# Later peer tiles, denser operand sums and a fourth accumulator bank in a fused attention and feed-forward kernel

### Which function is being tuned?

```python
xn = layernorm(x)                      # x: (4, 2048, 2048)
# linear attention, 64 heads of 32, relu on q and k
q, k, v = split(xn @ w_qkv.T)
vk  = einsum('bhen,bhdn->bhed', pad_ones(v), relu(k))
out = einsum('bhed,bhdn->bhen', vk, relu(q))
attn = (out[:, :, :-1] / (out[:, :, -1:] + 1e-15)) @ w_proj.T + b_proj
# feed-forward, both weights made ternary in groups of 64
h   = square(relu(xn @ ternary(W_fc).T))      # 2048 -> 8192
ffn = rms_norm(h) @ ternary(W_proj).T         # 8192 -> 2048
y = x + attn + ffn
```

### What does the change do?

Peer tiles start at unit 20 in place of unit 8. The operand sums start at unit 55 in place of 43, and a down-projection unit takes two steps of them in place of one; the copies on ScalarE that belong to steps 2 and 3 come in the unit after the step. The down-projection turns over four PSUM banks, the fourth of which is taken from the peer tiles' means; means and variances share bank 7, and the sums of squares at the end go to banks 0 and 1, with waits that keep the banks apart.

```diff
+def sum_steps(u):
+    steps, highs, left = {}, {}, [(b, i) for b in range(16) for i in range(5)]
+    while left:
+        steps[u] = []
+        for _ in range(1 if u % 16 < 8 else 2):
+            if left and not (left[0][1] == 4 and (left[0][0], 3) in steps[u]):
+                steps[u].append(left.pop(0))
+        for b, i in steps[u]:
+            if i in (2, 3):
+                highs.setdefault(u + 1, []).append((b, i - 2))
+        u += 1
+    return steps, highs
...
-    PEER = [{8 + 4 * i + k: i for i in range(8)} for k in range(5)]
-    BG = {43 + 5 * b + i: (b, i) for b in range(16) for i in range(5)}
+    PEER = [{20 + 4 * i + k: i for i in range(8)} for k in range(5)]
+    BG, SH = sum_steps(55)
...
# GpSimd
                         add_q(n)
-                        if u in BG:
-                            sums(*BG[u], h)
+                        for b, i in BG.get(u, []):
+                            sums(b, i, h)
...
                         accumulate(32 * (u // 16) + 4 * (u % 16 - 8) + k)
-                        if u in BG and k < 2:
-                            sums(*BG[u], k)
+                        if k // 2 < len(BG.get(u, [])):
+                            b, i = BG[u][k // 2]
+                            sums(b, i, k % 2)
...
# TensorE
-                e.matmul(pb[6][:, 0:4], ct[:, 3, :], pmv[:, :, 0], start=True, stop=True).then_inc(s_pa, 1)
+                e.matmul(pb[7][:, 0:4], ct[:, 3, :], pmv[:, :, 0], start=True, stop=True).then_inc(s_pa, 1)
...
-                e.matmul(pb[7][:, 0:4], ct[:, 3, :], psq[:], start=True, stop=True).then_inc(s_pa, 1)
+                e.matmul(pb[7][:, 8:12], ct[:, 3, :], psq[:], start=True, stop=True).then_inc(s_pa, 1)
...
-                if k >= 3:
-                    e.wait_ge(s_dne, k - 2)
+                if k >= 4:
+                    e.wait_ge(s_dne, k - 3)
...
-                    e.matmul(pb[3 + k % 3][:], lhs, hh[:, j, t], start=(j == 0), stop=False)
-                    r = e.matmul(pb[3 + k % 3][:], lhs, hl[:, j, t], start=False, stop=(j == 7))
+                    e.matmul(pb[3 + k % 4][:], lhs, hh[:, j, t], start=(j == 0), stop=False)
+                    r = e.matmul(pb[3 + k % 4][:], lhs, hl[:, j, t], start=False, stop=(j == 7))
...
                     e.wait_ge(s_qa, len(UP))
+                    e.wait_ge(s_upe, len(UP))
                     for th in range(2):
-                        e.matmul(pb[6 + th][:], ct[:, 0, :], gs[th][:], start=True, stop=True
+                        e.matmul(pb[th][:], ct[:, 0, :], gs[th][:], start=True, stop=True
...
                     e.wait_ge(s_kve, tt - 3)
+                elif tt < 2:
+                    e.wait_ge(s_msv, tt + 1)
+                elif tt == 3:
+                    e.wait_ge(s_dne, 32 * NCH)
...
# ScalarE
-                e.copy(stg[k % 4][:], pb[3 + k % 3][:]).then_inc(s_dne, 1)
+                e.copy(stg[k % 4][:], pb[3 + k % 4][:]).then_inc(s_dne, 1)
...
-                if u in BG and BG[u][1] >= 3:
-                    b, i = BG[u]
-                    sums_high(b, i - 3)
+                for b, h in SH.get(u, []):
+                    sums_high(b, h)
```

More of the change, by code:

```diff
@@ L721, in peer_spread @@
                 e.wait_ge(s_pa, 2 * i + 1)
-                e.tensor_tensor(pdf[:], pmv[:, :, 0], pb[6][:, 0:4], ALU.subtract)
+                e.tensor_tensor(pdf[:], pmv[:, :, 0], pb[7][:, 0:4], ALU.subtract)
                 e.drain()
@@ L731, in peer_scale @@
                 e.drain()
-                e.scalar_tensor_tensor(pnb[:], pb[6][:, 0:4], -1.0, prs[:], ALU.mult, ALU.mult
+                e.scalar_tensor_tensor(pnb[:], pb[7][:, 0:4], -1.0, prs[:], ALU.mult, ALU.mult
                                        ).then_inc(s_prs, 1)
@@ L871, in _ @@
                         e.wait_ge(s_ms, th + 1)
-                        e.tensor_scalar(rsr[:, th, :], pb[6 + th][:], 1.0 / HID, None, ALU.mult
+                        e.tensor_scalar(rsr[:, th, :], pb[th][:], 1.0 / HID, None, ALU.mult
                                         ).then_inc(s_msv, 1)
@@ L1037, in peer_root @@
                 e.wait_ge(s_pa, 2 * i + 2)
-                e.activation(psd[:], pb[7][:, 0:4], ACT.Sqrt, bias=bp[:, 16:17]).then_inc(s_psd, 1)
+                e.activation(psd[:], pb[7][:, 8:12], ACT.Sqrt, bias=bp[:, 16:17]).then_inc(s_psd, 1)
             def peer_normalise(i):
```

### Where does the old version spend its time?

How to read it: one execution, slowest core, us unless ns; L and a number is a source line. 1 busy time by engine, 2 the same in 40 slices (tenths; PEclk the granted TensorE clock), 3 DMA queues, 4 the chain that set the end, 5 groups by cost and what they waited for, 6 DMA issues and landing times.

```text
span 3809.7 us, 48221 instructions; the slowest of 8 cores (3799.8 to 3809.7 us)
## 1 busy us (share of the span) xinstructions
PE 3721.2 (98%) x17764; PEld 1719.4 (45%) x17764; DVE 2468.4 (65%) x2732; ACT 879.5 (23%) x1459; POOL 936.6 (25%) x886
## 2 busy tenths in 40 slices
PE   4989999999999999999999999999999999999999
PEld 3434444444444444444444444444444444444444
DVE  7999999989888888999243344443344336665232
ACT  4323324132222313223111211211221111111000
POOL 0413334465665756656100000000000000000000
PEclk8999999999999999999999999999999999999999
DMA  7444583947557393755824333424322331113442
GB/s 191 77 103 108 103 141 55 159 90 117 90 110 123 63 158 68 137 96 112 187 99 166 111 111 133 155 89 155 133 92 108 121 112 45 45 45 99 126 130 78
DMA packets 135046, 422.82 MB, mean 111 GB/s; under 512 B 10784, under 2 KB 43552, under 8 KB 119456
## 3 DMA queue, kind: packets, MB, share of 16 engines
q0 software_dynamic: 60160, 201.35, 27.9%
q1 hardware_dynamic: 74656, 218.39, 17.8%
HBM read 377.76 MB, written 109.05 MB: 128 GB/s over the span
## 4 chain that ended last, share of the span: by engine, by line
PE 88%; DVE 5%; DVEq 2%; DMA 2%; issue 1%; ACT 1%; POOL 1%; ACTq 0%; POOLq 0%
PE pb L631 10%; PE pb L633 10%; PE pb L632 10%; PE pb L566 10%; PE pb L567 10%; PE pb L550 9%; PE pb L549 9%; PE pb L673 6%; PE pb L674 6%; PE pb L675 6%; DMA acc<-stg 2%; DVE s L762 1%; DVEq L764 1%; DVE pos L780 1%; DVE pos L777 1%
## 5 line engine op out<-in xcount | busy, mean ns | idle before, releaser
L566 PE MATMUL pb<-hh,trn 128*128 128x512 bf16 x2048 | 780.6, 381 | 10.3 <-ACT stg L1078 9.8
L549 PE MATMUL pb<-xnh,trn 128*128 128x512 bf16 x2048 | 778.4, 380 | 5.3 <-DVE xnl L708 4.9
L567 PE MATMUL pb<-hl,trn 128*128 128x512 bf16 x2048 | 780.5, 381 | 0.0
L550 PE MATMUL pb<-xnl,trn 128*128 128x512 bf16 x2048 | 778.4, 380 | 0.0
L631 PE MATMUL pb<-wo,xo 128*128 128x512 bf16 x1792 | 679.2, 379 | 3.1 <-DVE wo L822 3.1
L632 PE MATMUL pb<-wo,xo 128*128 128x512 bf16 x1792 | 679.2, 379 | 0.0
L633 PE MATMUL pb<-wo,xo 128*128 128x512 bf16 x1792 | 679.2, 379 | 0.0
L762 DVE TENSOR_REDUCE s<-raw 128x256 f32<-128x2048 bf16 (+1 forms) x128 | 471.4, 3682 | 43.9 <-DMA raw<-w2d 17.1
L566 PEld LDWEIGHTS pb<-hh,trn 128*128 128x128 bf16 x2048 | 202.1, 99 | 255.5 <-issue 17.8
L549 PEld LDWEIGHTS pb<-xnh,trn 128*128 128x128 bf16 x2048 | 201.5, 98 | 248.2 <-issue 8.7
L1078 ACT COPY stg<-pb 128x512 f32<-128x512 f32 x256 | 149.8, 586 | 705.0 <-PE pb L567 618.3
(11 more groups left out here) (141 smaller groups left out, 4866.6 us busy)
## 6 DMA issues: line engine op xcount, KB each, us to landing
xo<-xop SPq DMA_DIRECT2D x56, 2048.0 KB, 9.2
acc<-stg POOLq DMA_DIRECT2D x256, 256.0 KB, 5.8
raw<-w1d POOLq DMA_DIRECT2D x64, 512.0 KB, 9.0
raw<-w2d POOLq DMA_DIRECT2D x64, 512.0 KB, 5.2
wr<-wkv POOLq DMA_DIRECT2D x16, 2048.0 KB, 9.5
wqr<-wqd POOLq DMA_DIRECT2D x32, 1024.0 KB, 5.8
bgx<-xop SPq DMA_DIRECT2D x16, 1024.0 KB, 12.7
xop<-bgo SPq DMA_DIRECT2D x16, 1024.0 KB, 6.5
```

What stands on the lines that cost most here:

```text
L549: e.matmul(pb[n % 3][:], w[:, k, :], xnh[:, k, t], start=(k == 0), stop=False)
L550: r = e.matmul(pb[n % 3][:], w[:, k, :], xnl[:, k, t], start=False, stop=(k == 15))
L566: e.matmul(pb[3 + k % 3][:], lhs, hh[:, j, t], start=(j == 0), stop=False)
L567: r = e.matmul(pb[3 + k % 3][:], lhs, hl[:, j, t], start=False, stop=(j == 7))
```

### What were the times without the change?

| what | value |
|---|---|
| median of 3 runs | 4068.48 us (3811.51 to 4460.56) |
| profiled execution, its own time | 3811.53 us |
| its span (slowest core) | 3809.7 us, cores 3799.8 to 3809.7 us |
| granted clock, mean of the cores | 0.990 to 0.994 |
| TensorE busy | 3721.2 us (98%) |
| VectorE busy | 2468.4 us (65%), but 170 to 188 of each 200 us in the units |
| ScalarE busy | 879.5 us (23%) |
| GpSimd busy | 936.6 us (25%) |
| chain that ended last | TensorE 88%, VectorE 5% |

### Faster or slower?

Faster: a run takes 0.8% less time than it did.

The changed kernel takes 3782.39 us (median of 5 runs) against 3811.86 us before, about 30 us less. They lie at 3779.28 to 3782.39 us for the changed kernel and at 3810.00 to 3811.86 us for the kernel before: ratio 0.992, 95% interval 0.9897 to 0.9942.

What follows compares the result with a forecast made beforehand. TensorE was taken to bound the units; 14.6 us of statistics waits, 4.6 us of lower clock and 9.8 us of copy waits gave 29 us at most. It took 25, from 3811.5 to about 3786 us, range 3772 to 3812 us.

Steps and rivals of the forecast that it cites:

- Peer tiles: At the first three peer tiles, nearly all of 14.6 us of TensorE waits and 4.6 us of lower clock go.
- Fourth bank: In the down-projection, one more group of slack, about 3.4 us, removes most of TensorE's 9.8 us of waits for copies.
- the sums: The operand sums, which now end earlier, were not what the key and value stage waited for; no size given.
- The counter-case: In units with sums, VectorE slows by 1 us each over some 54, TensorE starves 32 us, ending near 3818 us.

### Why was the prediction right, and where it was not?

The forecast was 3786 us, and the kernel took 3782.39 us against 3811.86 us before. The total was right; one of its terms came from another part of the change than the forecast said, and one loss was left out. The range, 3772 to 3812 us, would have held with hardly any gain as well, so the terms say more than the total.

The main cause of the measured gain is the later start of the peer tiles, the layer norm of the partner core's tokens: 17 to 19 of some 30 us come from it. Some 13 us come from copies out of the PSUM banks that are no longer late.

Peer tiles: right in mechanism and size. The forecast counted 14.6 us of waits for the statistics of the first three tiles and 4.6 us of lower clock behind them, and said that VectorE would be ahead by unit 20. With everything else of the change in place, peer tiles back at unit 8 cost 18 us (3800 us). Between two kernels that differ in the peer tiles alone the difference was 18.6 us: 14.7 us are waits, and behind the stops the granted clock was 0.79 and 0.63 over 9 us each in place of 1.00, by an estimate some 5.5 us. The reason is VectorE's lead: VectorE was the limit from the opening on (busy 92.7 of the 100 us before 200 us, with no wait for TensorE), and at unit 9 it reached the first tile's statistics only when TensorE already stood there; with no peer tile in between it needs 11.0 us for a unit's weights where TensorE needs 13.65 us. A start at unit 14 left 7.0 to 8.3 us of the waits and took 3791 us; a start at unit 20 left 1.2 us.

Fourth bank: this step failed. The forecast was that one more bank gives one more group of slack, about 3.4 us, and that this takes most of the 9.8 us that TensorE waited for copies. The 9.8 us did go, but in the changed kernel the new plan of the sums takes them, so this term of the total came out right by luck. With that plan alone, three banks and the old peer tiles, the copies cost TensorE at most 1.9 us and the kernel took 3801 us, some 13 us less than before. With the changed kernel put back to three banks the time stayed, 3781.6 to 3783.3 us. With the fourth bank alone the kernel took 3805 to 3808 us in six runs and 3839 us in one, in the six some 8 us less than before, and one copy still cost up to 5.5 us: the bank does give some slack, but not enough, and the new plan leaves no use for it that these runs show.

The forecast also left out the lower clock around these waits, 0.98, 0.99 and 0.97 over three stretches of 50 us in the kernel before, by an estimate 3 us. This fits a gain of some 30 us, a little above the 29 us that the forecast called the most.

What the forecast missed is why a copy was late. It waited for a staging buffer and so for the landing of an accumulating transfer that GpSimd issues. In unit 87, the last up-projection unit of its chunk, GpSimd had the two groups' squares and a step of sums with four tensor operations, and issued the first transfer of the next unit 8 us late; four transfers then went out together and took 19 to 20 us to land with the fourth bank alone. With that one step moved to the next unit, and the fourth bank kept, the waits for copies were 1.7 us or less and the time 3800 us, that of the kernel with the new plan alone. The new plan has that step in the next unit too. So a bank hides a part of the wait, and issuing the transfer in time removes nearly all of it. The forecast said of the sums only that no later stage waits for them, and did not ask what they delay on GpSimd's own queue.

The kernel before has a second late copy on three of its cores, 4.3 us near 1,834 us on the slowest, in a stretch where the DMA share is 1.04 while loads of the next stage run beside the accumulating transfers. TensorE no longer waits for it with the bank alone, nor with the rescheduled sums alone; which of those transfers makes it late was not isolated. The other 1.9 of the 9.8 us are two short waits near 1,107 and 1,129 us, whose cause was not sought.

The counter-case: right that VectorE would slow down, wrong that TensorE would starve. Denser sums were feared to slow VectorE by 1 us in each of 54 units with sums (the plan has 58), against slack of 35 us, which would end near 3818 us. The loss was of about that size: from 800 to 1750 us VectorE was busy 45.1 us more, an estimate of 0.8 us for each of the 58 units. But besides its waits for TensorE, which fell from 34.9 to 0.9 us between 600 and 1750 us, VectorE had also waited 19.3 us for loads of weights, and these waits fell to 1.5 us; the forecast had not counted them as slack. TensorE waited 0.6 us for weights, not 32 us.

The three parts are not independent in the program: the sums read what the peer tiles store, so peer tiles that end at unit 52 need sums that start later, and 80 steps from unit 55 do not fit before unit 128 at one step a unit. Peer tiles from unit 20 with the old sums were not tried.

### What carries over to other kernels?

When a buffer is released late, follow the release to the transfer and to the queue that issues it, before adding a buffer: here another bank alone left a wait of up to 5.5 us, and moving one step of work out of the way of the issuing engine took it out. Put work that one engine takes in program order from another where the producer has a lead, not right after an opening in which it was the limit; the producer's time for a unit against the consumer's tells how many units the lead takes. Before packing background work more tightly, look how much slack the engine beside it shows, its waits for loads included, since that is what pays.

### What did the hardware show that had not been expected?

GpSimd and VectorE slow each other by up to nearly a factor of two where their tensor operations overlap. In the kernel with the fourth bank alone the same GpSimd subtraction took 1.15 us in one place and 2.13 us a few microseconds later, beside VectorE's comparisons of 2,048 columns. VectorE's multiplication of 2,048 columns has a shortest time of 1,224 ns in the kernel before and in the changed kernel, with a median from 700 to 1700 us of 1,226 ns before and 1,953 ns after. In the changed kernel 21 of these 70 multiplications took 1.23 us, with 0.15 us of GpSimd tensor work beside them on average, and 47 took 2.44 us on average, with 2.24 us of it. The Trainium skill, page "GPSIMD Engine Reference", section "Key points", says that GpSimd shares its SBUF interfaces with VectorE and contends with VectorE instructions that run in a 2-port performance mode or have two SBUF inputs; the trace agrees in that the multiplication has two such inputs and slowed, with the 1,226 and 1,953 ns, while the reduction beside it, with one, stayed at 3.7 us. Two inputs are not the only case: a small VectorE operation with one input, 0.18 us long, took 1.49 us when it started with a GpSimd addition. These lines are of the kernel before; which performance mode it runs in, no run here shows.

```profile
911.62 1.45 POOL L444 TENSOR_TENSOR bgf<-bgx 128x512 f32<-128x512 bf16 x1
911.63 1.49 DVE L769 TENSOR_SCALAR sgb<-sg 128x32 bf16<-128x32 f32 x1
...
924.69 0.18 DVE L769 TENSOR_SCALAR sgb<-sg 128x32 bf16<-128x32 f32 x1
```

TensorE's granted clock was below full right behind the stops at the first peer tiles. In the kernel with the rescheduled sums alone, behind a wait of 9.5 us, it was 0.79 over the next 9 us and then 1.00. In the kernel before, matmuls right behind a stop of 8.1 us started 0.43 us apart, and 0.21 us apart some 5 us later, which are the levels of 1.2 and 2.4 GHz for 512 columns. The Trainium skill, page "TensorE: Matmul & The Clock Gate", part 1, says that the throttled state is the default and that activity releases it; the trace agrees, with the 0.43 and 0.21 us.

Four accumulating transfers of 256 KB, issued within 4 us together with two loads of 512 KB in the kernel with the fourth bank alone, landed 19.2 to 20.0 us after their issue, where the median of all transfers of this kind in the kernel before is 5.8 us. How much of this is the loads and how much the accumulating was not isolated.
